# Last results of the second token half: two output chunks added on VectorE, last ranks in two column halves

### What does this kernel compute?

```python
x = x + L0(x)   # base product + gated low-rank experts
x = x + L1(x)   # quantized weight + low-rank delta
x = x + L2(x)   # below, per batch element an adapter of rank 16
x = x + L3(x)   # below

# L2
gate = x @ W_gate.T + 0.5 * lora(x, A_gate, B_gate)
up   = x @ W_up.T   + 0.5 * lora(x, A_up, B_up)
act  = silu(gate) * up
down = act @ W_down.T + 0.5 * lora(act, A_down, B_down)

# L3
Bx  = einsum('bni,bri->bnr', x, B[adapter_ids])
out = einsum('bnr,bor->bno', Bx, A[adapter_ids]) * 16.0 / 16
```

### Which lines change?

In the last half, chunks 1 and 3 get no identity products: VectorE adds `down` to `y` for them ahead of time (`with_down`), and the L3 product starts their banks. The ranks are masked, split and stacked in two halves of 256 columns, and the last eight products go through the four chunks for the first half of the columns, then through the four for the second.

```diff
--- before.py
+++ after.py
@@ -198,8 +198,8 @@
                              "v_gh", "v_q", "v_w", "v_w1t"))
         v_step, a_step, a_n, a_low, v_own, v_idle, a_ident, a_dn, v_dn, a_out = (
             sem(n) for n in ("v_step", "a_step", "a_n", "a_low", "v_own", "v_idle", "a_ident", "a_dn", "v_dn", "a_out"))
-        v_zero, v_yf, v_tu, a_tg, a_sel, s_sel, v_tm, v_tl, v_act, v_al, v_wg, v_wd, v_ad, v_bl, v_out = (
-            sem(n) for n in ("v_zero", "v_yf", "v_tu", "a_tg", "a_sel", "s_sel", "v_tm", "v_tl", "v_act", "v_al", "v_wg", "v_wd", "v_ad", "v_bl", "v_out"))
+        v_sum, v_zero, v_yf, v_tu, a_tg, a_sel, s_sel, v_tm, v_tl, v_act, v_al, v_wg, v_wd, v_ad, v_bl, v_out = (
+            sem(n) for n in ("v_sum", "v_zero", "v_yf", "v_tu", "a_tg", "a_sel", "s_sel", "v_tm", "v_tl", "v_act", "v_al", "v_wg", "v_wd", "v_ad", "v_bl", "v_out"))
 
         p_chain, p_one, p_ad, p_bd, p_a3, p_b3 = (
             sem(n) for n in ("p_chain", "p_one", "p_ad", "p_bd", "p_a3", "p_b3"))
@@ -601,12 +601,18 @@
                     last = b3_product(1, c, dn_hi[:, c], dn_lo[:, c], False, c == KC - 1)
                 last.then_inc(s_t3, 1)
                 pe.wait_ge(a_ident, 1)
-                for o in range(KC):
-                    if o % 2 == 0:
-                        add(o, y_hi[:, o, half(1)], y_lo[:, o, half(1)], True)
-                    add(o, dn_hi[:, o], dn_lo[:, o], o % 2 == 1)
-                for o in range(KC):
-                    out_three(1, o, banks[o])
+                for o in (0, 2):
+                    add(o, y_hi[:, o, half(1)], y_lo[:, o, half(1)], True)
+                    add(o, dn_hi[:, o], dn_lo[:, o], False)
+                pe.wait_ge(p_a3, 4)
+                for p in range(2):
+                    pe.wait_ge(v_tl, 6 + p)
+                    cols = slice(p * 2 * BT, (p + 1) * 2 * BT)
+                    for o in range(KC):
+                        last = nc.tensor.matmul(ps[:, banks[o], cols], a3[:, 2 + p, o * P:(o + 1) * P], td[:, cols],
+                                                start=(o % 2 == 1 and p == 0), stop=True, skip_group_check=True)
+                        if p == 1:
+                            last.then_inc(s_o3, 1)
 
             def out_three(h, o, bank):
                 if h == 0 and o > 0:
@@ -900,7 +906,10 @@
             for c in range(KC):
                 act_e.wait_ge(s_dn, KC + c + 1)
                 cast(dn_hi[:, c], ps[:, DOWN + c]).then_inc(a_dn, 1)
-            ranks_hi(6)
+            for p in range(2):
+                cols = slice(p * 2 * BT, (p + 1) * 2 * BT)
+                act_e.wait_ge(v_tm, 4 + p)
+                cast(t_hi[:, cols], tm[:, cols]).then_inc(a_th, 1)
             for o, bank in ((0, GATE), (2, TDOWN)):
                 act_e.wait_ge(s_o3, KC + o + 1)
                 cast(y[:, o, half(1)], ps[:, bank]).then_inc(a_out, 1)
@@ -1262,8 +1271,24 @@
             for c in range(KC):
                 dve.wait_ge(a_dn, c + 1)
                 lo_of(dn_lo[:, c], ps[:, DOWN + c], dn_hi[:, c]).then_inc(v_dn, 1)
-            ranks_stacked(6, s_t3, 2, SPARE, 2.0)
             dve.wait_ge(v_yf, 2 * KC)
+
+            def with_down(o):
+                TT(y[:, o, half(1)], y[:, o, half(1)], ps[:, DOWN + o], ALU.add).then_inc(v_sum, 1)
+
+            with_down(1)
+            dve.wait_ge(s_t3, 2)
+            for p in range(2):
+                cols = slice(p * 2 * BT, (p + 1) * 2 * BT)
+                nc.vector.scalar_tensor_tensor(tm[:, cols], ps[:, SPARE, cols], 2.0, pair_mask[:, cols],
+                                               ALU.mult, ALU.mult).then_inc(v_tm, 1)
+            for p in range(2):
+                cols = slice(p * 2 * BT, (p + 1) * 2 * BT)
+                dve.wait_ge(a_th, 6 + p)
+                nc.vector.scalar_tensor_tensor(td[:, cols], t_hi[:, cols].bitcast(F32), minus_t_lo, tm[:, cols],
+                                               ALU.mult, ALU.add).then_inc(v_tl, 1)
+            with_down(3)
+            dve.wait_ge(v_sum, 2)
             for o, bank in ((1, UP), (3, DOWN)):
                 dve.wait_ge(s_o3, KC + o + 1)
                 TT(y[:, o, half(1)], y[:, o, half(1)], ps[:, bank], ALU.add).then_inc(v_out, 1)
```

### What did one profiled run look like?

The page is one execution under the profiler, slowest core; times in us unless marked ns, Lnnn a source line. Parts: engine busy times, 40 slices in busy tenths (PEclk is TensorE's granted clock), DMA queues, the critical chain, the costliest instruction groups (busy, mean ns, idle before and its releaser), DMA issues.

```text
span 295.9 us, 4878 instructions
## 1 busy us (share of the span) xinstructions
PE 288.2 (97%) x1463; PEld 238.8 (81%) x1463; DVE 180.2 (61%) x312; ACT 131.4 (44%) x227; POOL 69.6 (24%) x130
## 2 busy tenths in 40 slices
PE   8999999999999999999999999999999999999991
PEld 3698888887888888888888888888888888888890
DVE  5899999879975753345533465856384454332451
ACT  2789878336772433234342245432351443321131
POOL 0201000073007854222201220010656621020000
PEclk9999999999999999999999999999999999999998
DMA  6965232224434233423334332222855332400003
GB/s 161 401 218 167 83 112 66 80 60 126 145 107 158 80 115 142 135 101 118 79 134 140 107 118 62 84 71 78 243 179 176 102 110 96 142 1 0 35 0 144
DMA packets 22214, 34.60 MB, mean 117 GB/s; under 512 B 3700, under 2 KB 12020, under 8 KB 22196
## 3 DMA queue, kind: packets, MB, share of 16 engines
q1 hardware_dynamic: 21092, 34.04, 34.9%
q10 hardware_dynamic: 1104, 0.35, 0.5%
HBM read 32.29 MB, written 2.10 MB: 116 GB/s over the span
## 4 chain that ended last, share of the span: by engine, by line
PE 97%; DVE 0%; DVEq 0%; issue 0%
PE ps L366 26%; PE ps L367 26%; PE ps L368 26%; PE ps L512 3%; PE ps L394 3%; PE ps L377 2%; PE ps L571 2%; PE ps L543 2%; PE ps L541 2%; PE ps L384 1%; PE ps L472 1%; PE ps L562 1%; PE ps L447 1%; PE ps L618 0%; PE ps L592 0%; PE ps L591 0%
## 5 line engine op out<-in xcount | busy, mean ns | idle before, releaser
L366 PE MATMUL ps<-y_hi,wgu_hi 128*128 128x512 f32 x176 | 68.9, 391 | 0.0
L367 PE MATMUL ps<-y_lo,wgu_hi 128*128 128x512 f32 x176 | 68.8, 391 | 0.0
L368 PE MATMUL ps<-y_hi,wgu_lo 128*128 128x512 f32 x176 | 68.5, 389 | 0.0
L1323 POOL CAST ad<-adr 128x64 fp32r<-128x64 f32 (+1 forms) x22 | 8.2, 372 | 173.8 <-PE ps L368 136.5
L1149 DVE TENSOR_TENSOR act<-silu_g,ps 128x512 f32<-128x512 f32 x22 | 15.1, 686 | 55.1 <-PE ps L512 55.0
L683 ACT ACTIVATE act_hi<-act 128x512 fp32r<-128x512 f32 x22 | 13.9, 632 | 62.2 <-DVE act L1149 62.2
L368 PEld LDWEIGHTS ps<-y_hi,wgu_lo 128*128 128x128 f32 x176 | 33.1, 188 | 7.1
L366 PEld LDWEIGHTS ps<-y_hi,wgu_hi 128*128 128x128 f32 x176 | 33.0, 188 | 6.4 <-issue 0.2
L367 PEld LDWEIGHTS ps<-y_lo,wgu_hi 128*128 128x128 f32 x176 | 33.1, 188 | 6.0
L366 PE MATMUL ps<-act_hi,wd_hi 128*128 128x512 f32 x88 | 34.5, 392 | 0.0
L367 PE MATMUL ps<-act_lo,wd_hi 128*128 128x512 f32 x88 | 34.5, 392 | 0.0
(11 more groups left out here) (163 smaller groups left out, 511.9 us busy)
## 6 DMA issues: line engine op xcount, KB each, us to landing
wgu<-wgu_dram SPq DMA_DIRECT2D x22, 512.0 KB, 3.3
blr<-bgu_dram SPq DMA_DIRECT2D x88, 64.0 KB
wd<-wd_dram SPq DMA_DIRECT2D x22, 256.0 KB, 3.6
y<-x_dram SPq DMA_DIRECT2D x4, 512.0 KB, 8.1
out_dram<-y SPq DMA_DIRECT2D x7, 256.0 KB, 3.2
w<-w_dram SPq DMA_DIRECT2D x2, 512.0 KB, 8.1
w_room<-w_dram SPq DMA_DIRECT2D x2, 512.0 KB, 10.0
bdr<-bd_dram SPq DMA_DIRECT2D x8, 128.0 KB
```

The lines of the kernel that those rows point to most:

```text
L366: nc.tensor.matmul(out, w_hi, r_hi, start=start, stop=False, skip_group_check=True)
L367: nc.tensor.matmul(out, w_hi, r_lo, start=False, stop=False, skip_group_check=True)
L368: return nc.tensor.matmul(out, w_lo, r_hi, start=False, stop=stop, skip_group_check=True)
L1323: copy(ad[:, s, :, 0], ad_raw(j, h))
```

### How fast was the old version?

| | |
|---|---|
| time, median of 3 runs | 296.77 us (296.49 to 296.89) |
| profiled execution, its own time | 297.74 us |
| its span | 295.9 us |
| PE busy | 288.2 us, 97% |
| DVE, ACT busy | 180.2 us (61%), 131.4 us (44%) |
| chain that ended last | PE 97% of the span |
| PE clock granted | 1.00 from 281.5 to 289.4 us |
| DMA in 0.5 us slices from 290.0 us | 213, 402, 385, 381, 397, 246 GB/s (the stores of the last half) |

### What did the forecast say?

TensorE's stream, then the copies and stores behind it, were taken to set the end. Removing four products saves 0.93 us, some given back: 0.6 us off 296.77 gives 296.15 us, range 295.8 to 296.65.

### What happened to the run time?

The edit saved 0.57% of the run time.

The changed kernel takes 294.43 us (median of five executions, 294.31 to 295.2) where the kernel before takes 296.62 us (295.82 to 296.89, its three runs and two more). The ratio is 0.9943, with a 95% interval of 0.992 to 0.9967: faster, by 2.2 us between the medians, where 0.6 us were forecast and the range ended at 295.8 us.

The account below looks back on a forecast made before the run.

Parts of the forecast that it names:

- Four products fewer on TensorE shorten the path by 0.93 us, and some is given back: Last half: removing four identity products saves 0.93 us; later chunk completion leaves ScalarE's first copy 0.57 us earlier, VectorE's add 0.69.
- The ranks in halves come in time: Last ranks on VectorE: halves take 0.43 and 0.49 us, ready near 287.15 and 287.65, before TensorE wants them at 287.38 and 287.85.
- The add for chunk 3: VectorE's early add of `down` to `y`, ending near 288.35, with VectorE's first last add about 0.6 us earlier behind it.
- The stores run at about 390 GB/s one after another, so an earlier release moves the end by as much: Final stores: already running at about 390 GB/s one after another, so the first release counts as much as the last.

### Why was the prediction wrong?

**Four products fewer on TensorE shorten the path by 0.93 us, and some is given back.** Right, and the size too; the forecast was 0.6 us. Counted from the start of the last ranks, the first product with them starts 0.93 us earlier, and ScalarE's first copy 0.57 us and VectorE's first add 0.69 us earlier, since the chunks complete a little later each. The last add ends 0.69 us earlier. Against kernels of the old form whose stores were not delayed (3.36 us from the last add to the end) the changed kernel then needs 0.13 us more for its stores (3.49 us), as its first result comes only 0.57 us earlier. That leaves 0.56 us. Medians measured beside each other agree: with 66 settled waits added to both, the old kernel took 295.22 us and the changed one 294.59 us.

**The ranks in halves come in time.** Right. The halves took 0.42 and 0.48 us on VectorE, where 0.43 and 0.49 had been estimated, and TensorE never waited. The add for chunk 3, expected to hold the first of the last adds back by some 0.1 us, did not: that add still waited 0.26 us for TensorE. The halves are needed: with whole tiles TensorE waited 0.46 us and the path was only 0.22 us shorter than before.

**The stores run at about 390 GB/s one after another, so an earlier release moves the end by as much.** This is the step that failed. The forecast took the stores for a block of fixed length that starts earlier. In the profiled execution of the kernel before it was 5.6 us from the last add to the end, in the changed kernel 3.5 us. Both move the same 576 packets, and the burst takes 2.7 us in both. In the kernel before a fetch of 16 KB of TensorE's code fell half a microsecond into the stores, and store packets were still coming, at 23 to 35 GB/s, 2.2 us after the burst had ended. The change takes 11 instructions out of TensorE's program, and with them this fetch was gone from the span.

The traces side by side, in us (`tm` is VectorE's first step on the last ranks):

| kernel | last code fetch | stores begin | `tm` to last add | last add to end |
|---|---|---|---|---|
| before, two traces | 290.71; 290.88 | 290.20; 289.56 | 4.62; 4.62 | 5.61; 5.87 |
| before, 66 waits more | 283.66 | 289.75 | 4.62 | 3.36 |
| before, 12 instructions of settled waits fewer | none near the end | 290.08 | 4.62 | 3.36 |
| changed, two traces | none; 294.98, behind the end | 289.11; 289.17 | 3.94; 3.94 | 3.49; 3.49 |
| changed, 11, 14 and 66 more | 288.00; 287.53; 287.60 | 289.49; 289.00; 289.07 | 3.93; 3.93; 3.94 | 3.49; 3.49; 3.48 |

**The main cause of the measured gain** is that the last code fetch no longer falls into the stores; the shorter path, the only thing that was forecast, is the smaller part with some 0.6 us. The first part was shown without any of the change's work: the old kernel without 12 instructions of settled waits in the middle of TensorE's stream took 295.21 us against 296.22 us, and with 66 added, which moved the fetch to 283.66 us, 295.22 us against 296.48 us. That is 1.0 and 1.3 us. The spans agree: of the old kernel's 89 executions 40 had a span of 294.4 to 296.2 us, and none of the 81 of the seven other kernels one above 294.0 us. The mean span is 294.3 us for the old kernel, 293.3 and 293.5 us for the old kernel with 12 fewer and with 66 more, and 292.7 us for the changed one. Together the parts make 1.6 to 1.9 us; the 0.3 to 0.6 us that the medians of the first comparison show beyond that are no more than the old kernel's median shifts between one set of executions and the next (296.22 to 296.96 us).

**What stays open.** Two traces of the old kernel show the fetch inside the stores, and both have the long tail; that it is so in all 40 long spans is inferred. Giving the changed kernel 11 instructions back, to the exact old length, brought the fetch back but at 288.0 us, ahead of the stores, so it cost nothing within the span. The slow tail was therefore taken away in two ways but not brought back in any. The length alone does not say when the fetch comes: with 11, 14 and 66 instructions more it started 0.05 to 0.06 us before the last product did, and in the old kernel of the same length as the first of these 1.6 and 2.4 us after it. What sets the moment was not found. And 14 of the old kernel's 89 executions, and 5 of the changed one's 17, took 2.9 us and more beyond their span, where the others took 1.7 to 2.1. None of the 20 executions with 66 instructions more did. A part of the median's spread comes from there, in both kernels.

**What could have been read before.** The profiled execution took 297.74 us, a microsecond above the median, and its DMA rate fell from 385 GB/s to 25 GB/s for the last 2 us of the stores, with an instruction packet among them. The forecast used the burst and not the tail behind it.

The Trainium skill, Runtime: NRT & Kernel Launch, Instruction fetch mechanics, says that engines take their code in blocks of 16 KiB, 256 instructions, through a DMA queue that the sequencer drives, and calls the cost of a block boundary mostly hidden. The block size agrees with the 16,384 byte packets here, one per 227 to 256 TensorE records in the trace of the kernel before. The cost agrees for the fetch at 283.66 us, behind which TensorE stayed busy and the path kept its 4.62 us; for those at 290.71 and 290.88 us, among the last stores, it does not: 5.61 and 5.87 us from the last add to the end, against 3.36 us.

### What carries over to other kernels?

Look at the end of the DMA view before pricing a change near the end of a kernel: a burst of stores followed by a long stretch at a sixteenth of its rate, with an instruction packet inside, is time that a change in program length may give or take. Where a code fetch falls into the last stores, try taking out waits that are already settled, or adding harmless instructions far from the end; here that alone gave 1.0 to 1.3 us of 296. Where the fetch then lands has to be looked up in a trace, as it could not be foretold here. A kernel whose times fall into groups should be compared by its groups, or by many executions, and not by a median of five. And when products are removed ahead of a dependent chain, shorten the chain too, as the column halves did here, or the gain turns into a wait.

### What did the runs show of the hardware that was not expected?

- With a 16 KB code fetch of 1.48 and 0.93 us among the last stores, the last store packets came 2.2 and 2.5 us later than without it, more than the fetch's own length. In both traces the burst was over after some 2.7 us, and the last packet landed 4.95 and 5.20 us after the first had started; in the eight traces without such a fetch it is 2.74 to 2.75 us.
- In one execution of the changed kernel the next code fetch of TensorE's queue came after the kernel's last instruction, at 294.98 us with a span of 292.7 us; that execution took 295.67 us, 3.0 us above its span where most take 1.7 to 2.1. One trace only, so no more than a hint that the extra time beyond the span is such a fetch as well.
